# Triangle-product combine stage: sums over all 256 rows at once, b read once, and new buffers, on one Trainium2 core

**Trace summary.** One profiled execution on the slowest core, in us unless ns is written; L12 is line 12 of the kernel. 1 busy time (PEld: TensorE's weight loads), 2 busy tenths in 40 slices (PEclk: granted clock), 3 DMA queues, 4 the chain that ended last, 5 costly groups with the idle time before them and its releaser, 6 DMA issues. The chain is left out here.

```text
span 2231.2 us, 44386 instructions
## 1 busy us (share of the span) xinstructions
PE 1686.2 (76%) x11740; PEld 1127.2 (51%) x11740; DVE 1549.5 (69%) x4941; ACT 1179.3 (53%) x2674; POOL 1249.8 (56%) x1658
## 2 busy tenths in 40 slices
PE   5878838898736667947787873888774699999997
PEld 2444437787622226834444442777763444444442
DVE  6888712665657777856877872266566599999996
ACT  5898813333215556935766772333321666666651
POOL 5787703776767770005655660276676566666652
PEclk9999969999879998977999996999988599999999
DMA  3777647988753330976888874698876666666652
GB/s 113 203 189 195 171 117 204 302 292 269 236 166 89 94 89 1 189 170 203 250 255 246 234 213 114 197 304 281 271 237 194 160 181 186 187 181 186 183 153 81
DMA packets 475473, 423.18 MB, mean 190 GB/s; under 512 B 224690, under 2 KB 372402, under 8 KB 475314
## 3 DMA queue, kind: packets, MB, share of 16 engines
q1 hardware_dynamic: 402610, 303.87, 49.2%
q10 hardware_dynamic: 72704, 117.47, 15.7%
HBM read 236.68 MB, written 150.99 MB: 174 GB/s over the span
## 5 line engine op out<-in xcount | busy, mean ns | idle before, releaser
L699 PE MATMUL cp_pv<-cp_weight,cp_zt 64*128 64x320 f32 x2048 | 368.7, 468 | 102.5 <-ACT cp_zt L637 87.7
L257 POOL TENSOR_TENSOR cc_ln_rstd<-cc_ln_var,numbers 128x8 f32<-128x8 f32 x128 | 255.4, 1996 | 190.5 <-DVE cc_ln_var L248 181.4
L523 DVE SCALAR_TENSOR_TENSOR a_res<-cp_pv,cp_mask,cp_sig 128x64 f32<-128x64 f32 x1024 | 263.8, 322 | 127.6 <-ACT cp_sig L646 123.2
L829 PE MATMUL cc_sum<-a_res,cc_bch 128*128 (+1 forms) x2048 | 301.8, 297 | 65.2 <-DMA cc_bch<-b_scratch 62.3
L919 ACT ACTIVATE cc_p<-cc_sum 128x512 f32 (+1 forms) x128 | 135.9, 1062 | 384.1 <-PE cc_sum L829 258.8
L1540 DVE TENSOR_TENSOR ex_xe<-ex_spread,ex_xd 128x512 f32<-128x512 f32 x512 | 317.6, 683 | 21.3 <-PE ex_spread L1791 18.5
L646 ACT ACTIVATE cp_sig<-cp_pv 128x384 f32<-128x384 f32 x512 | 249.7, 493 | 128.9 <-PE cp_pv L699 126.6
L829 PEld LDWEIGHTS cc_sum<-a_res,cc_bch 128*128 128x128 f32 x2048 | 272.1, 206 | 88.7 <-issue 77.1
L699 PEld LDWEIGHTS cp_pv<-cp_weight,cp_zt 64*128 64x128 f32 x2048 | 183.8, 189 | 221.9 <-issue 193.2
L1807 PE MATMUL ex_po<-ex_xe,ex_expert 128*64 128x512 f32 x1024 | 250.6, 611 | 0.0
L897 POOL TENSOR_TENSOR cc_p<-cc_p,cc_g 128x512 f32 (+1 forms) x128 | 163.7, 1279 | 113.2 <-DVE cc_g L878 86.9
(11 more groups left out here) (187 smaller groups left out, 2991.8 us busy)
## 6 DMA issues: line engine op xcount, KB each, us to landing
cc_bch<-b_scratch SPq DMA_DIRECT2D x256, 256.0 KB, 3.9
gate_scratch<-cp_sig SPq DMA_DIRECT2D x128, 256.0 KB, 2.6
b_scratch<-cp_b_stage SPq DMA_DIRECT2D x128, 256.0 KB, 3.9
cc_g<-gate_scratch ACTq DMA_DIRECT2D x128, 256.0 KB, 4.4
after_conv<-cc_p ACTq DMA_DIRECT2D x128, 256.0 KB, 3.9
ex_xd<-ex_xt SPq DMA_DIRECT2D x256, 128.0 KB, 2.6
cp_x<-in_x SPq DMA_DIRECT2D x64, 256.0 KB, 3.3
cc_p<-in_x ACTq DMA_DIRECT2D x64, 256.0 KB, 3.5
```

The source lines that it names most:

```text
L257: pool.tensor_tensor(rstd[q][:], var[q][:], numbers[:, 0:1].to_broadcast([P, tiles]), ALU.pow).then_inc(scaled if shifts else known, 1)
L523: dve.scalar_tensor_tensor(a_res[:, h, :, row], bank[:, h, 3 * C:4 * C], mask_sb[:, h, row:row + 1], sig[u.mod(2)][:, 0, h, i, :], ALU.mul ...
L699: pe.matmul(pv[slot(u, i)][:, h, 0:COLS], zt[u.mod(2)][half, i * P:(i + 1) * P], weight[half, :], start=True, stop=True).then_inc(v_made, 1)
L829: ins = pe.matmul(psum[q][:, at:at + TI], bch[buf][:, k, :, c], a_res[:, k, bass.ds(s * SC + j * CH + c, 1), ih * TI:(ih + 1) * TI], start ...
```

**Timings so far.**

| what | value |
|---|---|
| device time, median of three (range) | 2231.13 us (2226.07 to 2234.45) |
| profiled execution's own time, its span | 2233.01 us, 2231.2 us |
| busy share of the span: PE, DVE, ACT, POOL | 76%, 69%, 53%, 56% |
| first combine stage, weights to last store | about 296.5 to 648 us |
| second combine stage | about 1365 to 1716 us |
| ACT copy of the sums, L919, mean | 1062 ns |
| POOL power, L257, mean; addition, L897, mean | 1996 ns; 1279 ns |
| Newton operation on POOL in `conv_project`, L558, start to start | about 0.32 us |
| DVE statistics, four in a row; scaling; gate | 0.87, 0.68, 0.69 us |
| b loads in both layers | 256 of 256 KB |

**Reference program.**

```python
p = jnp.einsum('bikc,bjkc->bijc', a, b)                 # sums over k, for each channel
x = _layer_norm(p, ln_out_w, ln_out_b) @ w_z + b_z      # over the 64 channels
g = jax.nn.sigmoid(zn @ w_g + b_g)
return x * g                                            # added to the block's input
```

**Change tried.** The sums cover all 256 rows i in one matmul, so there are two passes (one for each half of j) instead of four rounds of sums, and each chunk of b is read once: 64 loads for a layer. `ptile` becomes one tile of 256 rows. There are 64 steps of eight rows again. First come the 32 chunks of the first half and six of the second; the next 26 steps each carry one chunk. The second half's sums overwrite the first half of a (`a_res[:, 0]`), channel by channel; the other half of a (`a_res[:, 1]`), once all sums are made, holds eight gate buffers and four buffers each of the normalised and flipped rows for steps 32 to 63. In steps 0 to 31 six small buffers serve b (six, then two), one the normalised rows, one the flipped rows, two the gates. The power is replaced by a bit-pattern guess on VectorE and three Newton steps on GpSimd, for four steps' rows at a time. The loads of x, and the stores of steps 32 to 63, move from ScalarE's to SyncE's queue. The weights come packed in one array. The loops are unrolled.

```diff
-    TI = P
-    TILES = [(h, ih) for h in range(H) for ih in range(N // TI)]
-    STEPS = 16
...
-    BUFS = 3
...
+    CHUNKS = C // CH
+    SR = 8
+    STEPS = N // SR
     PAIRS = SR // 2
-    ROUNDS = len(TILES) + 1
-    last_step = len(TILES) * STEPS - 1
-
+    QUAD = 4 * SR
+    LAST = H * STEPS
+    ROOTS = 12
+    LEAD = 6
+    AHEAD = 6
+    SAFE = STEPS - 4
+    LATE_GATES = 8
...
-        prepare_weights(nc, tag + "p", weight, bias3, [(w["w_z"], w["b_z"])], w["ln_out_w"], w["ln_out_b"], ident)
...
+        po = [m.ps(f"po{q}") for q in range(3)]
+        fold_projection(nc, tag + "w", packed, weight, bias3, po)
+        ptile = m.sb("p", [P, N, C])
+        room = [m.sb(f"room{q}", [P, 512]) for q in range(6)]
+        stats = m.sb("stats", [P, 4, SR, 3])
+        half_var = m.sb("half_var", [P, QUAD])
+        shifted = m.sb("shifted", [P, QUAD], I32)
+        guess = m.sb("guess", [P, QUAD], I32)
+        root = m.sb("root", [P, QUAD])
+        rstd = [m.sb(f"rstd{q}", [P, 4, SR]) for q in range(2)]
+        psum = [m.ps(f"sum{q}") for q in range(3)]
         tp = [m.ps(f"tp{q}") for q in range(2)]
-        po = [m.ps(f"po{q}") for q in range(2)]
-
-        b_in = [m.sem(f"b_in{j}") for j in range(BUFS)]
+        late = a_res[:, 1].rearrange("p c i -> p (c i)").rearrange("p (q w) -> p q w", w=512)
...
+        def buffer(k):
+
+            if k < CHUNKS:
+                return k % 6, k // 6, k - 6
+            t = k - CHUNKS
+            q = t % 2
+            first_half = len(range(q, CHUNKS, 6))
+            return q, first_half + t // 2, k - 2 if t >= 2 else max(range(q, CHUNKS, 6))
...
+        def pn(n):
+            place = room[2][:] if n < STEPS else late[:, LATE_GATES + n % 4, :]
+            return place.rearrange("p (i c) -> p i c", c=C)
+
+        def pt(n):
+            return room[3][:] if n < STEPS else late[:, LATE_GATES + 4 + n % 4, :]
+
+        def gate_room(n):
+            return room[4 + n % 2][:] if n < STEPS else late[:, n % LATE_GATES, :]
+
+        def last_user(n):
+
+            return n - 1 if n < STEPS else n - 4 if n >= STEPS + 4 else -1
...
+        def gated_in(n):
+
+            if n <= STEPS:
+                return [n - 1] if n else []
+            if n == STEPS + 1:
+                return []
+            return [n - 2] if n < LAST else [LAST - 2, LAST - 1]
+
+        def p_rows(n, i, count):
+
+            at = n % STEPS * SR + i
+            if n < STEPS:
+                return ptile[:, at:at + count, :]
+            return a_res[:, 0, :, at:at + count].rearrange("p c i -> p i c")
+
+        def x_rows(n):
+            return ptile[:, n % STEPS * SR:(n % STEPS + 1) * SR, :]
...
+                def load_b(k):
+                    if k >= 2 * CHUNKS:
+                        return
+                    q, _, last = buffer(k)
+                    if last >= 0:
+                        sp.wait_ge(chunk_used, last + 1)
+                    sp.dma_start(room[q][:], b_dram[k // CHUNKS, k % CHUNKS].rearrange("p k b j c -> p (k b j c)")
+                                 ).then_inc(b_in[q], 16)
+
+                def load_x(n):
+                    if n < STEPS:
+                        sp.wait_ge(pn_made, n + 1)
+                    elif n % STEPS < SAFE:
+                        sp.wait_ge(stored_early, 16 * SAFE)
+                    else:
+                        sp.wait_ge(stored_late, 16 * (STEPS - SAFE))
+                    if n >= 4:
+                        sp.sem_inc(seen, 1)
+                        sp.wait_ge(added, n - 3)
+                        sp.sem_inc(seen, 1)
+                    sp.dma_start(x_rows(n), rows[0][:, n * SR:(n + 1) * SR, :]).then_inc(x_in[n % 4], 16)
+
+                def store(n):
+                    sp.wait_ge(added, n + 1)
+                    sp.dma_start(rows[2][:, n * SR:(n + 1) * SR, :], x_rows(n)).then_inc(stored, 16)
+
+                for k in range(CHUNKS + AHEAD + 2):
+                    load_b(k)
+                for n in range(STEPS):
+                    load_x(n)
+                    load_b(CHUNKS + AHEAD + n + 2)
+                for n in range(STEPS, LAST):
+                    load_x(n)
+                    if n >= STEPS + 4:
+                        store(n - 4)
+                for n in range(LAST - 4, LAST):
+                    store(n)
...
+                def add_up(k):
+                    q, before_it, _ = buffer(k)
+                    b = room[q][:].rearrange("p (k j c) -> p k j c", k=H, c=CH)
+                    pe.wait_ge(b_in[q], (before_it + 1) * 16)
+                    if k >= 3:
+                        pe.wait_ge(p_made, k - 2)
+                    for c in range(CH):
+                        for half in range(H):
+                            ins = pe.matmul(psum[k % 3][:, c * N:(c + 1) * N], b[:, half, :, c],
+                                            a_res[:, half, k % CHUNKS * CH + c, :], start=half == 0, stop=half == H - 1)
+                    ins.then_inc(chunk_used, 1)
...
+                for k in range(CHUNKS + AHEAD):
+                    add_up(k)
+                for n in range(STEPS):
+                    if n + AHEAD < STEPS:
+                        add_up(CHUNKS + AHEAD + n)
+                    if n:
+                        project(n - 1)
+                    flip(n)
+                for n in range(STEPS, LAST):
+                    flip(n)
+                    project(n - 1)
+                project(LAST - 1)
...
+                def measure(n):
+
+                    dve.wait_ge(p_made, CHUNKS if n < STEPS else 2 * CHUNKS)
+                    if n % 4 == 0 and n:
+                        dve.wait_ge(guessed, n // 4 * 3 - 2)
+                    for i in range(0, SR, 2):
+                        ins = dve.bn_stats(stats[:, n % 4, i:i + 2, :].rearrange("p t s -> p (t s)"),
+                                           p_rows(n, i, 2).rearrange("p t c -> p c t"))
+                    ins.then_inc(counted, 1)
+                    if n % 4 == 3:
+                        first_guess(n // 4)
...
+                def scale(n):
+                    dve.wait_ge(refined, (n // 4 + 1) * ROOTS)
+                    if n == 0:
+                        dve.wait_ge(chunk_used, CHUNKS)
+                    elif n == STEPS:
+                        dve.wait_ge(chunk_used, 2 * CHUNKS)
+                    elif last_user(n) >= 0:
+                        dve.wait_ge(flipped, last_user(n) + 1)
+                    dve.tensor_tensor(pn(n), p_rows(n, 0, SR), over(rstd[n // 4 % 2][:, n % 4, :], C), ALU.mult
+                                      ).then_inc(pn_made, 1)
...
+                for n in range(LEAD):
+                    measure(n)
+                for n in range(LAST):
+                    scale(n)
+                    if n + LEAD < LAST:
+                        measure(n + LEAD)
+                    for g in gated_in(n):
+                        gate(g)
+                for g in gated_in(LAST):
+                    gate(g)
...
+                def refine(quad):
+                    pool.wait_ge(guessed, quad * 3 + 3)
+                    if quad >= 2:
+                        pool.wait_ge(pn_made, (quad - 1) * 4)
+                    newton(pool, numbers, guess[:].bitcast(F32), half_var[:], root[:],
+                           rstd[quad % 2][:].rearrange("p n i -> p (n i)"), refined, quad * ROOTS)
+
+                def add(n):
+                    pool.wait_ge(gated, n + 1)
+                    pool.wait_ge(x_in[n % 4], (n // 4 + 1) * 16)
+                    pool.tensor_tensor(x_rows(n), x_rows(n), gate_room(n).rearrange("p (i c) -> p i c", c=C), ALU.add
+                                       ).then_inc(added, 1)
+
+                refine(0)
+                for n in range(LAST):
+                    if n % 4 == 2 and n + 4 < LAST:
+                        refine(n // 4 + 1)
+                    for g in gated_in(n):
+                        add(g)
...
+                def take_sums(k):
+                    act.wait_ge(chunk_used, k + 1)
+                    c0 = k % CHUNKS * CH
+                    to = ptile[:, :, c0:c0 + CH].rearrange("p i c -> p c i") if k < CHUNKS else a_res[:, 0, c0:c0 + CH, :]
+                    act.activation(to, psum[k % 3][:].rearrange("p (c i) -> p c i", c=CH), ACT.Copy).then_inc(p_made, 1)
...
+                for k in range(CHUNKS):
+                    take_sums(k)
+                fetch_gate(0)
+                fetch_gate(1)
+                for k in range(CHUNKS, CHUNKS + AHEAD):
+                    take_sums(k)
+                for n in range(STEPS + 2):
+                    if n + AHEAD < STEPS:
+                        take_sums(CHUNKS + AHEAD + n)
+                    take_flipped(n)
+                    if n >= 2:
+                        store(n - 2)
+                        if n < STEPS:
+                            fetch_gate(n)
+                    early = 2 * (n - (STEPS - AHEAD))
```

(166 more changed lines are left out.)

104 lines of the change are left out of this document (40 added, 64 removed).

**Outcome.** The edit saved 2.6% of the run time.

| | before | after |
|---|---|---|
| median of four runs (range) | 2232.79 us (2226.07 to 2236.63) | 2173.26 us (2170.34 to 2176.06) |
| profiled execution's own time, span | 2233.01, 2231.2 us | 2173.06, 2170.9 us |
| ratio after to before | | 0.9736 (95% interval 0.9709 to 0.9764) |

The kernel is faster by 59.5 us, just under half of the forecast 120.8 (2232.8 to 2112). The time lies above the forecast's range. Beside the experiments further down, the kernel before took 2226.9 us (first four) and 2227.1 us (last two), 6 less than here, so a difference between one of those runs and the changed kernel's 2173.3 is uncertain by some 6 us.

What follows compares the result with a forecast made beforehand. It took PE-paced sums, then a gate-buffer loop, then DVE and POOL as limits: 291 us a stage, 60 saved a layer, 120 in all, minus a few unforeseen. It predicted 2112 us, 8 in 10 between 2060 and 2165.

Steps and rivals of the forecast that it cites:

- The weights and the end: Both ends of a combine stage: one packed weight load of about 8 us, and 4 us at the end.
- One chunk of sums: Eight instructions of TensorE, paced by weight loads: 1.10 us at 128 columns, about 1.2 expected at 256.
- the saving of 64 us a stage for TensorE: Combine stage: with b read once, PE was to shed some 64 us a layer.
- 32 chunks, 40 us: First half's sums: 32 chunks at 1.25 us each take 40 us, plus 4 to start.
- The steps with sums: First 32 steps: loop through two gate buffers, about 7.6 us for two steps, so 3.8 each, 122 in all.
- The forecast of 3.2 us for TensorE: PE's work in one step with sums: 1.2 + 1.4 + 0.6 = 3.2 us.
- Six chunks ahead: Second half's first chunks: two buffers, about 2.5 us each, statistics and roots hidden beneath, 17 us.
- The late steps: Last 32 steps, without sums: DVE and POOL need 2.3 us each, about 3.0 with collisions and lower clock, 96 in all.
- four Newton roots in one: Late steps: roots for four steps made together cost about 1.0 us a step, for 2.0 of the power.
- The old last round: Kernel before, round of 68 us without sums: steps take 3.9 us, loaded by POOL and a PE at clock 0.79.
- The steps of 4.5 us in the rounds before: Kernel before, middle rounds of 72 us: 4.5 us a step, with PE and DMA limits both close.

Runs made afterwards that it cites:

- first four: Changed kernel with the sums' columns halved, 2131.89 us; without gate fetches in steps 2 to 31, 2129.1; without x loads in steps 0 to 31, 2160.86; with the old power, 2231.62.
- last two: Kernel before with one multiplication as the combine stages' root, 2223.06 us; changed kernel with shallow late buffers (two gate, two normalised, two flipped), 2213.68 us.

**Why the prediction was right in direction and wrong in size.**

The main cause of the measured 59.5 us: the 64 steps of eight rows of each stage take less time, in the first stage 225.5 us from first flip to last where they took 269.6. Of these 44 us some 15 are gone because the old kernel's changes of tile are, where one step came 10.6, 10.4 and 6.2 us after another. The rest is in the steps themselves: 4.2 to 4.4 us in the three middle rounds and 3.5 in the last one became 4.0 for 32 steps and 3.2 for the other 32. The weights and the end gave 9 us more, and the sums ahead of the first step took 21 back.

Two parts of the change carry the gain together. With GpSimd's power put back alone the kernel took 2231.6 us, ratio 1.001 to the kernel before; with the late buffers made shallow alone it took 2213.7. The same cheap root in the old order gave only 4 us (2223.1, ratio 0.998, interval 0.996 to 1.000). There GpSimd paced only the last ten steps or so of a stage (busy for 26.9 of 27 us), which fell from 3.3 to 3.1 us; the four to six before them went round a ring of copy, projection and flip at half clock, 3.86 us with either root; and in the middle rounds TensorE is busy for 183 of 214 us with the DMA engines at 0.87. So neither the new order with b read once nor the cheap root makes the gain alone: with the power in the new order GpSimd is busy for 99 of 110 us of the late steps, and Newton's steps for four steps at a time take that limit off. What reading b once, by itself, is worth was not tried.

Point by point:

- **One chunk of sums, forecast 1.2 us: wrong, and the step that failed.** The forecast took a chunk of eight instructions, 1.10 us at 128 columns, to be paced by its weight loads, so that 256 columns would cost hardly more. It took 1.73 us. With the matmuls cut to 128 columns and nothing else changed, a chunk fell to 0.94 us, the 32 chunks of the first half from 58.8 to 36.5 us, and the kernel from 2173.3 to 2131.9 us. So the columns set it: four products of 256 columns in 1.73 us are 1.69 ns a column, about four periods of the 2.4 GHz clock that the window's granted clock of 0.96 is near. The Trainium skill, "FP8 and Floating Point Precision", section TensorE Precision Notes, has true FP32 at four passes through the array; an estimate by it is 4 x 256 x 4 / 2.4 GHz = 1.71 us, and the trace agrees. The 1.10 was itself too high for the old chunk, a span with an overlapped end where 0.94 is the time from chunk to chunk, so the saving of 64 us a stage for TensorE was really 10. The term "32 chunks, 40 us" is 19 us too low a stage, 38 of the 61 us by which the forecast missed; 15 of the 19 are the price of a chunk (0.48 times 32), the rest the first chunk, 3.8 us at a granted clock of 0.50, and the last copy. The profile before had a row that warns of it, in the stage behind (start, duration):

```profile
750.52 0.30 PEld L1104 LDWEIGHTS si_po<-si_zt,si_weight 128*128 128x128 f32 x2 [1.24 <-ACT si_zt L1120]
750.52 1.12 PE L1104 MATMUL si_po<-si_zt,si_weight 128*128 128x512 f32 x2 [1.00 <-ACT si_zt L1120]
```

  One product of 512 columns (two instructions) takes 1.12 us where its two weight loads take 0.30: columns cost time once there are enough of them. (Scaled down, 2.2 ns a column, it would have put the chunk at 2.2 us, too high, but not at 1.2.) At 128 columns the busy times of the two are so close (PEld 56.9 and PE 60.6 of 72 us) that they can't tell which of them sets the pace.
- **The steps with sums, forecast 3.8 us by the loop through two gate buffers: right, within 0.2.** Measured 3.98 and 3.84 us in the two layers. Without gate fetches a step fell to 3.2 to 3.3 us and the kernel to 2129 us; with the sums' columns halved it stayed at 3.91. The forecast of 3.2 us for TensorE came out near by luck (3.28 where one step follows another without a wait): the chunk cost 0.5 more, and projection with its bias and flip together 1.55 from start to start, not the 2.0 of the added spans.
- **Six chunks ahead, 17 us: right** (16.2). The statistics and roots lay beneath them, as forecast.
- **The late steps, forecast 3.0 us by VectorE and GpSimd: within 0.2** (3.17). GpSimd and VectorE are each busy for 79 of 96 us. With the power back a step took 3.67 us, and with shallow buffers 3.81, so both GpSimd's load and the depth count. What the forecast didn't see is how much hung on it: "four Newton roots in one" stood there as a detail of 1.0 us a step, and without it the whole gain, 58 us, is gone.
- **The old last round, forecast's reading "3.9 us a step, by GpSimd and a slow TensorE": true of each in its own part.** The 3.9 is that of the first four to six steps, where TensorE at half clock sets it and GpSimd doesn't. The last ten or so take 3.3 us, and there it is GpSimd. The steps of 4.5 us in the rounds before hold the changes of tile; without them they are 4.2 to 4.4. The forecast had no term for these changes, which gave some 15 us a stage.
- **Not in the sum: what the unchanged stages give back.** The products of the stage behind the first combine run over 183.6 us after and 175.6 before. Its first 32 us had a granted clock of 0.50 (1.2 GHz) all through, against 0.81 before:

```profile
658.00:690.00 32.00, 16.83 (x53) 7.41 (x54) 21.58 (x76) 12.29 (x17) 19.44 (x10) 0.81 0.35 103
```

  In the other runs that stretch took 178.0 to 183.1 us, so part of the 8 us may be chance. Why the clock rose later wasn't tried.

Together: 2 x 19 us for the chunks, 2 x 5 for the steps with sums, 2 x 3 for the late steps, 2 x 4 at the end, 7 outside the two stages, less some 8 for weights, the chunks ahead and a better second stage, make up the 61 us.

**What to carry to other kernels.**

Price a wider matmul twice: by columns and by weight loads. Busy times in which both are equally dear tell nothing of either one's growth. Take an instruction's price from start to start, not from the span of a group, whose end overlaps what follows. Before a step is priced by the mean of a round, look for stretches in it that differ: here the changes of tile and the slow clock. Where a new order of the work takes a limit off, ask at each engine what its step is then; the part that decided here was twelve small operations for four powers on an engine that had been the limit of only some ten steps in 64, and putting it into the old kernel alone looked useless. A loop through two buffers is priced by its latencies, and it hides what the engines inside it cost.

**What the runs showed of the hardware.**

- An fp32 product of 128 x 128 weights, two instructions, costs 0.43 us for 256 columns (1.73 us for four) and 0.24 for 128 (0.94 for four), weight loads within it, from start to start at full clock.
- GpSimd's addition of 128 x 512 took 1.27 us before and 1.65 to 1.94 at the median of each half after, with VectorE's scaling beside it up to 1.99 us for 0.68. The timeline after:

```profile
559.59 3.15 POOL L887 TENSOR_TENSOR cc_p<-cc_p,a_res 128x512 f32<-128x512 f32 x2
559.66 1.99 DVE L856 TENSOR_TENSOR a_res<-a_res,cc_rstd 128x512 f32<-128x512 f32 x1 [1.97 <-POOL cc_rstd L636]
```

  The Trainium skill, "SBUF — State Buffer", section SBUF: two separate sides, has the two engines take turns on a shared port pair, held for a whole instruction when VectorE has two SBUF inputs. The trace agrees: the first of the two additions takes its usual 1.26 us and the scaling beside it waits (1.99 for 0.68), then the second takes 1.93 while the scaling ends. No run here took the overlap away.
- Twelve dependent GpSimd operations on 128 x 32 elements take 3.9 us (0.32 from start to start), less than two powers on 128 x 8 (2.0 each).
